# A MetaFormer kernel whose third expert layer runs only the routed pairs of three quarters of its tokens

**Trace summary.** One profiled execution on the slowest core, in us unless ns is written; L12 is line 12 of the kernel. 1 busy time (PEld: TensorE's weight loads), 2 busy tenths in 40 slices (PEclk: granted clock), 3 DMA queues, 4 the chain that ended last, 5 costly groups with the idle time before them and its releaser, 6 DMA issues.

```text
span 927.0 us, 16356 instructions
## 1 busy us (share of the span) xinstructions
PE 806.4 (87%) x5605; PEld 391.1 (42%) x5605; DVE 498.0 (54%) x1792; ACT 400.7 (43%) x742; POOL 422.8 (46%) x549
## 2 busy tenths in 40 slices
PE   5777699957799999888787988899999998998897
PEld 2233222325566666663223874333233335553231
DVE  5998955523444555534642653636565454434653
ACT  2001066613455555434442543434343333655663
POOL 2677366452333333323435864353735452015454
PEclk9999999978999999985887997999999999969999
DMA  9510023310000000002341004132222310003334
GB/s 185 101 32 12 11 95 122 104 51 1 2 1 2 3 2 2 2 1 70 116 147 37 2 1 128 44 118 78 86 80 76 99 35 2 1 1 93 93 94 137
DMA packets 48693, 52.56 MB, mean 57 GB/s; under 512 B 18832, under 2 KB 27172, under 8 KB 48612
## 3 DMA queue, kind: packets, MB, share of 16 engines
q1 hardware_dynamic: 47588, 50.46, 19.2%
q0 software_dynamic: 1024, 1.05, 0.6%
HBM read 49.78 MB, written 1.70 MB: 56 GB/s over the span
## 4 chain that ended last, share of the span: by engine, by line
PE 66%; DVE 15%; issue 7%; POOL 5%; ACT 5%; DMA 1%; POOLq 1%; SPq 0%; DVEq 0%; ACTq 0%
PE ps L696 19%; PE ps L701 12%; PE ps L1217 5%; PE ps L1125 4%; DVE best L398 3%; DVE code L401 3%; PE ps L1262 2%; PE ps L1212 2%; PE ps L626 2%; PE ps L1187 2%; PE ps L1611 2%; PE ps L1591 1%; DVE work L942 1%; ACT work L816 1%; PE ps L1812 1%
## 5 line engine op out<-in xcount | busy, mean ns | idle before, releaser
L696 PE MATMUL ps<-xT,wall 64*128 64x512 f32 x576 | 168.6, 667 | 6.4 <-ACT work L816 2.9
L701 PE MATMUL ps<-work,down 128*64 128x512 f32 x576 | 159.8, 635 | 8.0 <-POOL work L1068 6.7
L816 ACT ACTIVATE work<-ps,b1t 128x512 f32<-128x512 f32 x160 | 100.3, 684 | 79.7 <-PE ps L696 79.6
L942 DVE TENSOR_TENSOR work<-aq,ps 128x512 f32<-128x512 f32 x128 | 82.2, 683 | 94.8 <-PE ps L696 90.2
L1061 POOL TENSOR_TENSOR work<-xT,cwb 128x512 f32<-128x512 f32 x64 | 81.3, 1274 | 93.0 <-PE ps L696 76.3
L811 ACT ACTIVATE aq<-ps 128x512 f32<-128x512 f32 x128 | 69.4, 595 | 116.5 <-PE ps L696 116.4
L1080 POOL TENSOR_TENSOR work<-work 128x512 f32<-128x512 f32 x56 | 71.0, 1269 | 68.8 <-DVE work L968 67.2
L696 PEld LDWEIGHTS ps<-xT,wall 64*128 64x128 f32 x576 | 53.2, 201 | 106.9 <-issue 101.2
L968 DVE SCALAR_TENSOR_TENSOR work<-ps,b1t,cwb 128x512 f32<-128x512 f32 x64 | 47.9, 748 | 67.3 <-PE ps L701 52.3
L696 PE MATMUL ps<-work,wall 64*128 64x512 f32 x256 | 72.1, 640 | 9.9 <-DVE work L942 5.3
L289 PE MATMUL ps<-mt,xf 128*128 128x512 f32 x128 | 65.2, 635 | 16.9 <-DVE code L401 16.2
(11 more groups left out here) (229 smaller groups left out, 1401.2 us busy)
## 6 DMA issues: line engine op xcount, KB each, us to landing
cwb<-weight_rows SPq DMA_DIRECT2D x320, 128.0 KB, 3.0
wall<-in_L_ffn_w_dram SPq DMA_DIRECT2D x4, 512.0 KB
wall<-in_L_ffn_W_dram SPq DMA_DIRECT2D x4, 256.0 KB
out_dram<-tokens SPq DMA_DIRECT2D x8, 128.0 KB, 2.6
tokens<-in_x_dram SPq DMA_DIRECT2D x1, 896.0 KB, 6.0
ak<-in_L_conv_emb_dram SPq DMA_DIRECT2D x2, 256.0 KB, 3.5
zq<-in_L_conv_emb_dram,code POOLq DMA_INDIRECT x32, 2.4
down<-in_L_ffn_W_dram SPq DMA_DIRECT2D x2, 256.0 KB
```

Source lines behind the costliest of these rows:

```text
L696: ins = pe.matmul(m.ps[:, bank + half, :], m.wall[r, at + g * P:at + (g + 1) * P], x[r, :], start=True, stop=True)
L701: ins = pe.matmul(m.ps[half * C:half * C + C, bank, :], m.down[l][:, n % G, :], m.hid[:, n % 3, half, :], start=start, stop=True, skip_gro ...
L816: act.activation(m.hid[:, n % 3, half, :], m.ps[:, 2 * (n % 2) + half, :], ACT.Gelu, bias=bias)\
L942: dve.tensor_tensor(m.hid[:, n % 3, half, :], m.silu[:, n % 2, half, :], m.ps[:, 2 + half, :], ALU.mult)\
```

**Old kernel.**

| | before |
|---|---|
| time, median of 3 runs | 926.06 us (924.16 to 927.58) |
| the profiled execution's own time: its span | 927.0 us |
| TensorE (PE) busy | 806.4 us, 87% |
| VectorE (DVE) busy | 498.0 us, 54% |
| GpSimd (POOL) busy | 422.8 us, 46% |
| ScalarE (ACT) busy | 400.7 us, 43% |
| share of the chain of waits on TensorE / VectorE | 66% / 15% |
| first and last gating product of layer 2's experts start | 569.0 / 770.8 us |

**Reference program.**

```python
def _L2_conv_ref(x, W, bias):
    dots = jnp.einsum('bcp,bcq->bpq', xf, xf)
    ...
    sim = jnp.square(jax.nn.relu(dots / denom))
    tx = jnp.einsum('oc,bcq->boq', W, xf) + bias[None, :, None]
    out = jnp.einsum('bpq,boq->bop', sim, tx)
...
def _L2_ffn_ref(x, gate_w, gate_b, w1, w2, w3):        # 16 experts, 64 -> 128 -> 64
    probs = jax.nn.softmax(jnp.einsum('bsd,de->bse', x, gate_w) + gate_b, axis=-1)
    top_probs, top_idx = jax.lax.top_k(probs, 2)
    top_probs = top_probs / jnp.sum(top_probs, axis=-1, keepdims=True)
    dispatch = jnp.sum(jax.nn.one_hot(top_idx, n_experts, dtype=x.dtype) * top_probs[..., None], axis=-2)
    hidden = jax.nn.silu(jnp.einsum('bsd,edh->bseh', x, w1)) * jnp.einsum('bsd,edh->bseh', x, w2)
    expert_out = jnp.einsum('bseh,eho->bseo', hidden, w3)
    return jnp.einsum('bseo,bse->bso', expert_out, dispatch)
```

**Change tried.** Supers 0, 1 and 2 of layer 2 no longer run all experts. In the conv stage, as each group of four images is finished, TensorE, ScalarE and VectorE route that super, count with small matmuls how many of the 2,048 (token, expert) pairs go to each expert, and give each pair a row in a table of 32 tiles of 128 rows: the first 16 tiles belong to the 16 experts, the others take what is over 128 for an expert. GpSimd scatters the normalised tokens into that table in DRAM by 16 indirect transfers per super. In the expert stage a step takes four tiles: it loads their rows, turns them by matmuls with the identity, forms both up products per tile in the two halves of the array, the SiLU and the product of 512 columns, and the down product with the tokens as rows, which goes to DRAM. For tiles 16 to 31 the weights come from a combined copy in DRAM by an expert number that VectorE wrote and SyncE reads. GpSimd gathers the results, two rows for each token, and VectorE weighs and adds them. A super has 8 steps. Super 3 still runs 16 units, four of them between the steps of supers 1 and 2 and twelve at the end; its inputs are scaled on VectorE instead of GpSimd. The norm of the conv of layer 2 is done per super, for supers 0 and 1 in the expert stage of layer 1; the norm of the next conv moves partly from GpSimd to VectorE. The copy of the weights and the zeroing of the tables are made at the start of the kernel, and some semaphore waits at its start are dropped.

```diff
+    for k, w in enumerate((d.L2_ffn_w1, d.L2_ffn_w2)):
+        q.dma_start(m.w123[:, k * C:(k + 1) * C, 0:P], w).then_inc(s.scratch_made, 16)
+    q.dma_start(m.w123[:, :, P:P + C], d.L2_ffn_w3).then_inc(s.scratch_made, 16)
+    zero = m.maxes[:, :, :, :].rearrange("p t g c -> p (t g c)").unsqueeze(1).broadcast_to([P, 4, 512])
+    for k in range(ROWSETS):
+        q.dma_start(m.inrows[k].rearrange("(p r) c -> p (r c)", r=SLOT_TILES).rearrange("p (a n) -> p a n", a=4), zero)\
+            .then_inc(s.scratch_made, 16)
...
-UNITS = [SUPERS * g for g in GROUPS]
+SPARSE = 3
+DENSE = (4, 4, SUPERS - SPARSE, 4)
+UNITS = [n * g for n, g in zip(DENSE, GROUPS)]
...
+        for sb in range(SPARSE):
+            if j == ROUTED[sb]:
+                dve.wait_ge(s.c2_added, 4 * sb + 4)
+                router_stats(sb)
+                router_moments(sb)
+            elif j == ROUTED[sb] + 3:
+                rank(sb)
+                hits(sb)
+            elif j == ROUTED[sb] + 4:
+                positions(sb)
+            elif j == ROUTED[sb] + 5:
+                slots(sb)
+            elif j == ROUTED[sb] + 6 and sb < SPARSE - 1:
+                shares(sb)
...
+    scale, centre, norm = c2_pool_norm(pool, m, s)
+    for sb in (2, 3):
+        scale(sb)
+        centre(sb)
+        norm(sb, 0)
+        norm(sb, 1)
+    pool.drain().then_inc(s.part_done, 1)
+    scale, normalise, scatter = top_pool_routing(pool, m, s)
+    last_scale, _, _ = ffn_pool_norm(pool, m, s, 2)
+    normalise(0)
+    normalise(1)
+    scatter(0, 0)
+    scatter(0, 1)
+    normalise(2)
+    scatter(1, 0)
+    last_scale(SPARSE)
+    scatter(1, 1)
...
+ROUTED = (4, 8, 12)
+SLOT_TILES = 32
+ROWSETS = 3
+SCRATCH = 16 * (3 + ROWSETS)
...
+    def place(sb):
+        pe.wait_ge(s.r_mask, sb + 1)
+        w = ST * E
+        pe.matmul(m.ps[:, 7, P:P + w], m.tri[:, :], m.mask[:, :], start=True, stop=False)
+        for t in range(1, ST):
+            pe.matmul(m.ps[:, 7, P + t * E:P + w], m.every[:, :], m.mask[:, 0:w - t * E], start=False, stop=(t == ST - 1))
+        for t in range(ST):
+            ins = pe.matmul(m.ps[:, 7, P + w:P + w + E], m.every[:, :], m.mask[:, t * E:(t + 1) * E], start=(t == 0),
+                            stop=(t == ST - 1))
+        ins.then_inc(s.r_counted, 1)
+    return tokens, logits, place
...
+def top_dve_routing(dve, m, s):
...
+    def slots(sb):
+        steps = m.sort[:, P:P + 7]
+        flat = [P, 2 * ST, E]
+        hit = m.hit[:, :, :, 0:E].rearrange("p k t e -> p (k t) e")
+        dve.wait_ge(s.r_placed, sb + 1)
+        o.then(dve.tensor_reduce(m.rank[:, :], m.pick[:, :, :], AX, ALU.add))
+        o.then(dve.tensor_tensor(m.pick[:, :, :], hit, bcast(m.lift[:, :].unsqueeze(1), flat), ALU.mult))
...
+                                 bcast(m.iota[:, :].unsqueeze(2), [P, OVER, E]), ALU.is_le))
+        o.then(dve.tensor_reduce(m.place0[:, :], m.cmp[:, :, :], AX, ALU.add))
+        dve.tensor_scalar(m.later[:, sb, :], m.place0[:, :], float(E - 1), None, ALU.min).then_inc(s.r_tab, 1)
...
+    def scatter(sb, k):
+        if sb == 0 and k == 0:
+            pool.wait_ge(s.scratch_made, SCRATCH)
+        pool.wait_ge(s.r_fx, sb + 1)
+        pool.wait_ge(s.r_pos, sb + 1)
+        for t in range(ST):
+            at = k * ST + t
+            pool.indirect_dma_start(m.inrows[sb], bass.IndirectOffsetOnAxis(ap=m.slot[:, sb, at:at + 1], axis=0),
+                                    m.fx[sb][:, 2 * (t % TQ) + t // TQ, :], None).then_inc(s.scattered[sb], 16)
+    return scale, normalise, scatter
...
+def top_sync(sp, nc, m, s, d):
...
+    def fetch(sb, pairs):
+        for pr in pairs:
+            u = 8 * sb + pr
+            if u >= SLOTS:
+                before = u - SLOTS
+                sp.wait_ge(s.g_y, 8 * (before // 8) + 4 + before % 8 // 2 + 1)
+            for tile in (16 + 2 * pr, 17 + 2 * pr):
+                k, landed, _ = late(sb, tile)
+                e = experts[sb][tile - 16]
+                sp.dma_start(m.wlate[:, k, :], m.w123[bass.ds(e, 1)].rearrange("e h c -> (e h) c")).then_inc(s.f_slot[landed], 16)
...
+    def rows(q):
+        sb = q // 4
+        if q % 4 == 0:
+            sp.wait_ge(s.scattered[sb], 16 * 2 * ST)
+        if q >= 3:
+            sp.wait_ge(s.g_ts, 2 * (q - 3) + 2)
+        flat = m.inrows[sb].rearrange("(p r) c -> p (r c)", r=SLOT_TILES)
+        sp.dma_start(m.rin[:, q % 3, :], flat[:, q % 4 * 512:(q % 4 + 1) * 512]).then_inc(s.rows_in[q % 3], 16)
+    def store(q):
+        sp.wait_ge(s.g_yc, q + 1)
+        flat = m.outrows[q // 4].rearrange("(p r) c -> p (r c)", r=SLOT_TILES)
+        sp.dma_start(flat[:, q % 4 * 512:(q % 4 + 1) * 512], m.ysb[:, q % 2, :]).then_inc(s.rows_out[q % 4], 16)
...
+def top_pe(pe, nc, m, s):
...
+    def turn(n):
+        q = n // 2
+        pe.wait_ge(s.rows_in[q % 3], 16 * (q // 3 + 1))
+        if n > 1:
+            pe.wait_ge(s.g_xs, n - 1)
+        for i in range(4):
+            at = n % 2 * 256 + i * C
+            for a in range(2):
+                ins = pe.matmul(m.ps[a * C:a * C + C, 4 + 2 * (n % 2), i * P:(i + 1) * P], m.rin[:, q % 3, at:at + C], m.ident[:],
+                                start=True, stop=True)
+        ins.then_inc(s.g_ts, 1)
...
+    def up(n):
+        pe.wait_ge(s.g_xs, n + 1)
...
+        for i in range(4):
+            tile = 4 * (n % 8) + i
+            if tile == SLOT_TILES - 1:
+                continue
+            if tile >= 16:
+                k, landed, count = late(n // 8, tile)
+                pe.wait_ge(s.f_slot[landed], count)
+            for half, up_at in enumerate(("up", "up2")):
+                r = slice(half * C, half * C + C)
+                at = w[up_at] + tile * P
+                wt = m.wall[r, at:at + P] if tile < 16 else m.wlate[r, k, 0:P]
+                ins = pe.matmul(m.ps[:, 2 * (n % 2) + half, i * P:(i + 1) * P], wt, m.xs2[r, n % 2, i * P:(i + 1) * P],
+                                start=True, stop=True)
+        ins.then_inc(s.g_up, 1)
...
+    def down(n):
+        pe.wait_ge(s.g_hid, n + 1)
+        if n % 2 == 0:
+            pe.wait_ge(s.g_yc, n // 2)
+        for i in range(4):
+            tile = 4 * (n % 8) + i
+            if tile == SLOT_TILES - 1:
+                continue
+            wt = m.down[2][:, tile, :] if tile < 16 else m.wlate[:, late(n // 8, tile)[0], P:P + C]
...
+    def sparse(sb, also):
+        steps = sparse_steps(sb)
+        turn(steps[0])
+        turn(steps[1])
+        up(steps[0])
+        for n in steps:
+            if n + 1 in steps:
+                up(n + 1)
+            if n + 2 in steps:
+                turn(n + 2)
+            also(n)
+            down(n)
...
+    def gate(n):
+        dve.wait_ge(s.g_silu, n + 1)
+        if n > 2:
+            dve.wait_ge(s.g_y, n - 2)
+        dve.tensor_tensor(m.hid2[:, n % 3, :], m.silu2[:, n % 2, :], m.ps[:, 2 * (n % 2) + 1, :], ALU.mult).then_inc(s.g_hid, 1)
...
+def top_dve(dve, nc, m, s):
...
+    def add(sb):
+        dve.wait_ge(s.gathered[sb % 2], MOVED + 16 * 2 * ST * (sb // 2 + 1))
+        for k in range(2):
+            for t in range(ST):
+                x = m.X[:, sb * ST + t, :]
+                ins = dve.scalar_tensor_tensor(x, m.got[:, sb % 2, k * ST + t, :], m.probs[:, sb, k, t:t + 1], x, ALU.mult, ALU.add)
+            if k == 0:
+                o.then(ins)
...
+    def last_also(n):
+        if n == 4:
+            add(0)
+        elif n == 5:
+            scale_inputs(2)
+        elif n == 6:
+            stats(0)
+            moments(0)
+        elif n == 9:
...
+    sparse(0, first_also)
+    combine(SPARSE)
+    sparse(1, second_also)
+    for n in FIRST_UNITS:
+        unit(n)
+    sparse(2, lambda n: None)
+    for n in LAST_UNITS:
+        unit(n)
+        last_also(n)
+    add(2)
+    stats(2)
+    moments(2)
+    x = m.X[:, SPARSE * ST:TILES, :].rearrange("p (h t) c -> p h t c", h=2)
+    dve.wait_ge(s.f_bps, S0 + SUPERS)
+    dve.tensor_tensor(x, x, m.ps[:, 6, :].rearrange("p (t h c) -> p h t c", t=TQ, h=2), ALU.add).then_inc(s.f_added, 1)
+    norm(1)
+    norm(2)
+    dve.wait_ge(s.f_added, S0 + SUPERS)
...
+def top_pool(pool, nc, m, s):
...
+    def gather(sb):
+        for k in range(4):
+            pool.wait_ge(s.rows_out[k], 16 * (sb + 1))
+        if sb > 1:
+            pool.wait_ge(s.top_added, sb - 1)
+        for at in range(2 * ST):
+            pool.indirect_dma_start(m.got[:, sb % 2, at, :], None, m.outrows[sb],
+                                    bass.IndirectOffsetOnAxis(ap=m.slot[:, sb, at:at + 1], axis=0))\
+                .then_inc(s.gathered[sb % 2], 16)
```

More of the change, by code:

```diff
@@ L929, in add @@
             dve.wait_ge(s.f_kept, sb + 1)
-        bank = 7 if f["gated"] else 6
-        dve.tensor_tensor(x, x, m.ps[:, bank, :].rearrange("p (t h c) -> p h t c", t=TQ, h=2), ALU.add)\
+        dve.tensor_tensor(x, x, m.ps[:, 6, :].rearrange("p (t h c) -> p h t c", t=TQ, h=2), ALU.add)\
             .then_inc(s.f_added, 1)
[L934 to L943, removed]
```

(136 more changed lines are left out.)

647 lines of the change are left out of this document (436 added, 211 removed), and 4 rows, old and new, of the table SEMS.

**Forecast.** The prediction took TensorE to set the pace of layer 2's experts and VectorE to limit the conv stage ahead. It summed 926 - 40 (experts) + 13 (conv stage) + 4 (end) + 2 (copies) = 905 us, range 876 to 932 us.

**After the run.** Run time went up by 0.63%.

The changed kernel takes 932.86 us (median of 20 runs, 928.69 to 937.28) against 927.29 us (922.62 to 931.33, 20 runs) for the kernel before it on the same chip: a ratio of 1.0063, with a 95% interval of 1.0045 to 1.0080. It is slower by 0.6%. The profiled execution of after has a span of 933.5 us.

The account below looks back on a forecast made before the run.

Parts of the forecast that it names:

- What the experts' stage would win: Layer 2's expert stage, paced by TensorE: 170 us in place of 210, so 40 us won.
- the two rows I took the costs from: Profile rows of similar matmul shapes: 7.2 / 80 = 0.09 us and 20.2 / 128 = 0.16 us a record.
- The 24 steps: Expert stage, three supers: 16 turning, 16 up and 8 down records a step, about 4.1 us each, 99 us in all.
- 14 us for them: Expert stage: filling the pipeline at the three supers' starts, with rows fetched after the previous super's last store, about 14 us.
- The step that failed: Stages around layer 2's experts: conv stage ahead about 13 us longer, the end behind some 4 us longer.
- my 17: Time given back around layer 2's experts: 13 us in the conv stage and 4 us at the end.
- The 2 us for the copies at the start: Start of the kernel: the added copies cost perhaps 2 us.
- VectorE's three routings: Conv stage of layer 2: routings with places and slots, 16 us each, make VectorE the limit; stage about 13 us longer.
- VectorE's work behind the last unit: End of layer 2's experts: the third super's sum and norms come after the last unit, some 4 us.
- The rival that I named: Expert steps bound by transfers and four-engine hand-over at 5.2 us: adds 26 us, ends at 931 us; slower by over 0.5%: 0.15.

**Why the prediction was wrong.**

In short: the experts' stage won what was forecast, but the stage ahead of it and the end behind it gave back 40.9 us where I had put 17. That is the main cause of the outcome, 932.86 us in place of 905.

**What the experts' stage would win: right in sum, wrong in its terms.** I forecast 170 us in place of 210, 40 us won. From the first product to the last down product it took 169.3 us in place of 207.9, 38.6 us won. But a step of four tiles came every 3.15 us where nothing waited, not 4.1: its groups of matmuls took 1.09, 1.16 and 1.10 us and overlap a little, and one of the two rows I took the costs from includes matmuls at the lower clock (1.97 us for eight records, against 1.10). The 24 steps are 24 x 3.15 = 76 us, not 99. What the steps were too dear in, the waits were too cheap in. I had 14 us for them; the three supers (1,024 tokens each) took 44.4, 33.7 and 31.3 us, 109.4 in all, which leaves 34. The last tiles of each super waited 4.1 to 4.4 us for weights, the routing of the fourth super lay between the steps of the first, and the second super's rows were fetched only behind the first's last store (5.0 us of wait). That the two errors cancelled was luck.

**The step that failed: what the stages around the experts give back.** The prediction put 13 us on the conv stage ahead of them and 4 us on the end behind them. Measured were 26.6 us (57.2 to 83.8 us) and 14.3 us (11.2 to 25.5 us). These 40.9 us are more than the 38.6 us won, and the 24 us by which they pass my 17 are most of the 28 us from 905 to 932.86 us. The 2 us for the copies at the start are not shown: that stretch took 507.5 us before and 509.0 us after, but 503.5 to 513.6 us in seven further kernels that are the same up to there.

**Why the conv stage grew by twice the forecast.** I took VectorE's three routings as the only limit, at an estimated 16 us each. But VectorE was busy for only 55.6 of the 83.8 us (31.2 of 57.2 before). Three queues, each worked off in order, waited for one another: from 549 to 593 us TensorE, VectorE and GpSimd were each busy for about 31 of 44 us. GpSimd scatters the first super by sixteen indirect transfers, 1.26 us from start to start, 20.2 us; the norm of the third super stands behind them in its queue, and TensorE, in its own order, cannot go on to the next output matmuls before it has turned that norm's result. Ahead of it, after waits of 0.60, 1.14 and 1.06 us for VectorE and GpSimd, TensorE's granted clock had fallen: it was 0.51 from 549 to 593 us, about 1.2 GHz, and TensorE worked slowly while the transfers ran. Behind the last image 10.6 us passed, with VectorE sorting the third super, ahead of a barrier that the first super did not need it for.

The runs bear out the pieces. With filler matmuls alone the clock stayed at 1.00 until 569 us, and TensorE then waited 8.32 us for the norm: no gain (935.53 us). With the norm moved between the transfers as well, the wait was 1.23 us and the kernel took 925.81 us; the moved norm without the filler was not run. With the third super's row numbers worked out behind the barrier alone it took 928.91 us. With sorting done once (the second and third super take the first's row numbers), the images (the part of the stage up to its last output matmul) stayed at 73.4 us and only what is behind them fell, from 10.6 to 4.4 us.

The Trainium skill, "DMA: Bandwidth & Descriptors", section "Latency and other measured facts", gives about 1 us to the first byte of a transfer that GpSimd issues, and puts it down to writing its descriptors in software. In this case's trace such an instruction takes 0.96 us on GpSimd, which fits; when the first byte moves, no row here shows. "Perfetto Trace Analysis" of the Trainium skill, section "DMA Instruction — SWDGE (GPSIMD)", says that the profile ends such an instruction when its descriptors are written and not when the data has moved. The trace agrees: the later supers' scatters landed 2.1 us and the gathers 2.4 us after their issue in the median, while the next one starts after 1.26 us, so that the 20.2 us are time of GpSimd and not of the transfers.

**Why the end grew by 14 us and not by 4.** VectorE's work behind the last unit, which I had, is one part. The other I had not: at the barrier GpSimd's drain, the instruction with which its part of the barrier begins, lasted 9.6 us, from 766.41 to 776.0 us, while its last operation had ended at 768.1 us and VectorE's part of the barrier at 770.3 us. With the drain replaced by a count the tail took 19.1 us, 6.4 less, and the kernel 927.58 us, 5.4 us less by the ratios. The 7.9 us by which that tail is still longer than before, with TensorE waiting for VectorE, are twice the 4 that I had.

**The rival that I named did not happen.** It had the steps bound by transfers at 5.2 us, a figure that stood in no row, and an end at 931 us. That the time came close to it was luck: the steps took 3.15 us.

With the filler, the moved norm, the late row numbers and no drain at that barrier together, the same sorting, steps and transfers took 914.11 us, a ratio of 0.9817 (0.9782 to 0.9852) to before, where the change had 1.0063. So it was mostly the order of the work around the experts that made the change lose, not the work it added to them.

**What stays open.** Even then the conv stage took 76.6 us against 57.2 before, so these edits removed 7.2 of the 26.6 us that it grew by; the rest has no cause shown. In the single traces the edited stretches account for 13.3 of the 22.8 us between 1.0063 and 0.9817. With filler and moved norm VectorE is busy for 37.84 of 43 us there, which fits the forecast that VectorE sets the pace in the end, but sorting once on top of them shortened the images only from 70.1 to 66.5 us and did not change the kernel's time beyond the intervals; the fillers fill what becomes free. The 2 us by which the last expert stage differs, from its first product to the end (92.0 before, 94.2 after, 91.2 to 94.4 in the runs), were not followed up.

**What to carry to other kernels.**

When work is taken out of a stage that is bound by one engine, add up what its preparation and its clearing away put into the queues of the other engines, in their order, and look at what stands behind it there: here 38.6 us were won in the stage, and 40.9 us given back on both sides of it. Sixteen cheap looking transfers are 20 us of an engine's queue, so put a short operation that another engine waits for between them. Here a filler that held the clock won nothing by itself, since TensorE then waited 8.32 us for another queue; with that wait shortened as well, 10.5 us were won. Whether shortening the wait would have been enough was not tried. Where a drain falls matters too: moved to a barrier where no engine waited for it, it cost nothing.

**What the runs showed of the hardware.**

GpSimd's drain was dear where it was the first behind the 96 indirect transfers of layer 2. At the barrier behind the gathers, the last of which was issued at 757.64 us, it lasted 9.6 us, some 8 us beyond the engine's last operation, and ended 15 us after VectorE had begun to add what the last gathers brought (760.91 us). The drains at GpSimd's other barriers took 0.9 to 3.4 us in the two traces. Without this drain GpSimd's next operation started in time, and the drain at the next barrier, 53 us behind the last transfer, lasted 9.33 us instead of 1.14. So it was not data under way that it waited for; what it was, the runs don't show.

TensorE's granted clock fell although it had not been idle for more than 1.14 us at a time in the 30 us before: the waits ahead of 549 us were 0.60, 1.14 and 1.06 us, one of 1.41 us followed, and 0.51 was granted from 549 to 593 us. Filler matmuls ahead of each image, with waits of at most 0.40 us from 529 to 560 us, held it at 1.00.
